# The seventh unit of each cross layer: from one full-precision product to a split product held in PSUM

### Which function is being tuned?

```python
def _cin_forward(x, Ws, bs):          # x: 512 x 32 x 16, float32
    x0 = x; h = x; xs = []
    for i in range(3):
        B, F, E = x0.shape
        G = h.shape[1]                # 32, 64, 64
        z = (x0[:, :, None, :] * h[:, None, :, :]).reshape(B, F * G, E)
        y = relu(einsum('oc,bce->boe', Ws[i], z) + bs[i][None, :, None])
        if i != 2:
            half = y.shape[1] // 2
            x_keep, h = y[:, :half, :], y[:, half:, :]
        else:
            x_keep, h = y, y
        xs.append(x_keep)
    return sum(concatenate(xs, axis=1), axis=2)
e = stack([tbl_f[ids[:, f]] for f in range(32)], axis=1)
z = _cin_forward(e, [W0, W1, W2], [b0, b1, b2])
h = concatenate([z, dense_ctx], axis=1)
h = maximum(h @ W_top1 + b_top1, 0.0)
h = maximum(h @ W_top2 + b_top2, 0.0)
y = h @ W_top3
```

### What was edited?

The seventh unit (k = 6) of layers 1 and 2 has kind D in place of P. A D unit is a split unit: VectorE writes its product to PSUM (`z_psum`, a ring of 2), ScalarE rounds it from there, and VectorE, not GpSimd, subtracts to make the left-over part, after its multiply for the eighth unit. In layer 2 of the last chunk the unit is of kind S, because the MLP's sums use that PSUM. The weights of this unit move from `w_plain` to `w_high` and `w_low`, which are made at the start.

```diff
-KINDS = "PSPSPSPP"
+KINDS = "PSPSPSDP"
 SPLIT_UNITS = [k for k in range(UNITS) if KINDS[k] != "P"]
 PLAIN_UNITS = [k for k in range(UNITS) if KINDS[k] == "P"]
 SPLITS = len(SPLIT_UNITS)
```

### Where does the old version spend its time?

One profiled execution on the slowest core, in us unless ns is written; L12 is line 12 of the kernel. 1 busy time (PEld: TensorE's weight loads), 2 busy tenths in 40 slices (PEclk: granted clock), 3 DMA queues, 4 the chain that ended last, 5 costly groups with the idle time before them and its releaser, 6 DMA issues.

```text
span 536.1 us, 4217 instructions
## 1 busy us (share of the span) xinstructions
PE 496.0 (93%) x1412; PEld 267.2 (50%) x1412; DVE 384.6 (72%) x345; ACT 212.3 (40%) x270; POOL 385.3 (72%) x245
## 2 busy tenths in 40 slices
PE   0138999999999999999999999999999999999998
PEld 0014555555555455555555555555555555555452
DVE  1226779778797887878787978788796779795610
ACT  1212534435353534435353535453443535252303
POOL 6705887979686888879797888787897969555400
PEclk9988999999999999999999999999999999999899
DMA  6697979899796979797998979697979899794000
GB/s 214 154 206 200 200 166 232 161 226 194 195 212 183 215 186 202 184 224 144 244 185 221 201 197 225 172 210 193 208 168 209 166 237 188 183 211 115 1 0 0
DMA packets 51896, 96.95 MB, mean 181 GB/s; under 512 B 5409, under 2 KB 10753, under 8 KB 51874
## 3 DMA queue, kind: packets, MB, share of 16 engines
q1 hardware_dynamic: 47778, 95.62, 79.9%
q0 software_dynamic: 4096, 1.06, 1.7%
HBM read 95.09 MB, written 1.57 MB: 180 GB/s over the span
## 4 chain that ended last, share of the span: by engine, by line
DMA 52%; PE 15%; POOL 12%; DVE 8%; SPq 6%; issue 5%; ACT 1%
DMA xrep<-x_rows 40%; POOL gathered L280 10%; DMA gathered<-table,idx 8%; PE y L476 7%; DVE z_plain L345 4%; SPq L256 3%; DMA x_rows<-gathered 3%; DVE rest_whole L329 2%; POOL rest_parts L287 2%; DVE z_whole L345 1%; PE y L466 1%; SPq L241 1%; PE h L534 1%; PE y L453 1%; PE y L455 1%
## 5 line engine op out<-in xcount | busy, mean ns | idle before, releaser
L476 PE MATMUL y<-z_plain,w_plain 128*128 128x512 f32 x640 | 303.3, 596 | 9.6 <-DVE z_plain L345 9.6
L296 POOL TENSOR_TENSOR z_low<-z_whole,z_high 128x1024 fp32r<-128x1024 f32 x96 | 225.8, 2377 | 66.2 <-ACT z_high L549 66.0
L345 DVE TENSOR_TENSOR z_plain<-xrep,h 128x1024 f32<-128x1024 f32 x160 | 190.4, 1213 | 81.8 <-DMA xrep<-x_rows 47.1
L476 PEld LDWEIGHTS y<-z_plain,w_plain 128*128 128x128 f32 x640 | 121.2, 190 | 105.1 <-issue 89.8
L549 ACT ACTIVATE z_high<-z_whole 128x1024 fp32r<-128x1024 f32 x96 | 101.3, 1055 | 156.2 <-DVE z_whole L345 156.2
L280 POOL DMA_INDIRECT gathered<-table,idx x128 | 130.8, 1022 | 36.9 <-issue 36.6
L345 DVE TENSOR_TENSOR z_whole<-xrep,h 128x1024 f32<-128x1024 f32 x96 | 116.3, 1211 | 0.2 <-POOL z_low L296 0.2
L453 PE MATMUL y<-z_high,w_high 128*128 128x512 f32 x192 | 100.9, 525 | 0.0
L466 PE MATMUL y<-z_low,w_high 128*128 128x512 f32 x192 | 97.7, 590 | 2.3 <-POOL z_low L296 2.3
L439 PE MATMUL y<-z_plain,w_sb 128*128 128x512 f32 x128 | 59.6, 608 | 25.2 <-DVE z_plain L338 25.2
L455 PE MATMUL y<-z_high,w_low 128*128 128x512 f32 x192 | 75.7, 394 | 0.0
(11 more groups left out here) (27 smaller groups left out, 70.7 us busy)
## 6 DMA issues: line engine op xcount, KB each, us to landing
xrep<-x_rows SPq DMA_DIRECT2D x64, 1024.0 KB, 17.8
rot<-x_rows SPq DMA_DIRECT2D x32, 512.0 KB, 5.6
rot<-x_rows SPq DMA_DIRECT2D x16, 256.0 KB, 3.1
gathered<-table,idx POOLq DMA_INDIRECT x128, 8.5
rest_rot<-x_rows SPq DMA_DIRECT2D x16, 128.0 KB, 2.1
w_plain<-w SPq DMA_DIRECT2D x2, 640.0 KB, 7.3
x_rows<-gathered SPq DMA_DIRECT2D x16, 64.0 KB, 2.0
xrep<-top SPq DMA_DIRECT2D x2, 512.0 KB, 8.6
```

Source lines behind the costliest of these rows:

```text
L296: nc.gpsimd.tensor_tensor(out=z_low[:, no % SPLIT_RING, :, :], in0=z_whole[:, whole_no[layer, c, k] % WHOLE_RING, :, :], in1=z_high[:, no ...
L345: return nc.vector.tensor_tensor(out=to, in0=xrep[:, c % 2, UNIT * k:UNIT * (k + 1), :], in1=h[layer - 1][:].unsqueeze(1).to_broadcast([P, ...
L476: last = nc.tensor.matmul(y_of(layer, c)[:], w_plain[layer][:, j, t, :], z_plain[:, no % PLAIN_RING, t, :], start=k + t == 0, stop=False)
```

### How fast was the old version?

| what | value |
|---|---|
| median of 3 runs | 536.05 us |
| the profiled execution's own time, and its span | 537.88 us, 536.1 us |
| TensorE busy | 496.0 us (93%) |
| VectorE busy | 384.6 us (72%) |
| GpSimd busy | 385.3 us (72%) |
| ScalarE busy | 212.3 us (40%) |
| mean DMA rate | 181 GB/s |
| one 128x1024 multiply on VectorE | 1.21 us |
| one 128x1024 left-over part on GpSimd | 2.38 us |
| one 128x1024 rounding on ScalarE | 1.06 us |
| chain that ended last, largest share | DMA `xrep` from DRAM, 40% |

### What happened to the run time?

The kernel now needs 0.5% less time.

The changed kernel takes 534.0 us (median; 530.2 to 539.09), the kernel before, in the same rounds, 537.02 us (532.5 to 540.62): a ratio of 0.995, with an interval of 0.9925 to 0.9974. It is faster, by 3.0 us, about a quarter of the TensorE time that the change saves by its count. Ratios compare executions in the fast state alone and need not be the quotient of the medians.

What follows compares the result with a forecast made beforehand. The prediction took TensorE to bound the steady state, with DMA close behind. From 536 us it took 11 us of TensorE saving and added 6.5 us (transfers and gathers 6, start-up 0.5): about 531.5 us, range 524 to 542 us.

Steps and rivals of the forecast that it cites:

- TensorE bounds the steady state: Between 60 and 450 us TensorE is busy for 388 of 390 us at full clock, with DMA close behind.
- the way to slower: Path from xrep through rest product, gathers, store: 1.2 us more cost 0.6 us in 14 chunks, 543 us; chance of slower 0.28.
- only about 1 us of lead: In the case for slower: all the lead there is to be won against the longer xrep path.
- its main sum: Whole kernel: 536 us less 11 us of TensorE, plus 6.5 us taken back and start-up, about 531.5 us.
- The saving on TensorE: A split unit takes 1.38 us against a plain unit's 1.73: about 0.35 us a unit, 11 us over 32 units.
- transfers and gathers take back 6 us: Part of the 11 us saved is lost, as transfers run hardly ahead and GpSimd's gathers start later: 6 us.
- gathers later by the new subtraction: GpSimd's gathers start later, because the rest product they follow comes after VectorE's new subtraction.
- a slack of 1.1 us: Layer 2's first left-over part is done at about 214.95 us and used at 216.08.
- about 90% busy: VectorE, busy for 318 of 390 us, is brought to about 90% by two subtractions a chunk.
- The subtraction in layer 2 and the rounding on ScalarE: Added per unit: subtraction about 1.21 us, in layer 2 fitting the 2.3 us a chunk xrep wait; ScalarE rounding 1.06 us.

### Why was the prediction right in its direction and wrong in its size?

The forecast was 531.5 us, 4.5 us below the 536 us known then. It came out faster, at 534.0 us, 3.0 us below the kernel before; the time lies in the range of 524 to 542 us.

The main cause of the outcome: the pace is set by a loop over two chunks, from the landing of `xrep` over VectorE's rest product, GpSimd's eight gathers, the store and the `rot` and `xrep` reads to the landing two chunks later (58.4 us in the kernel before), and TensorE has no step in it. Taking 14.7 us of work off TensorE, with nothing added, brought 2.8 us (533.0 us). With gathers and stores issued earlier, on the other hand, the kernel without the change took 535.4 us and the changed one 528.6 us, 6.9 us apart.

The step that failed is "TensorE bounds the steady state", read from 388 of 390 us busy and carried over to the changed kernel. In the kernel before it held for most of the time: of 12 chunks in its trace 9 took 29.18 to 29.20 us, TensorE's own pace. In the changed kernel it did not hold: TensorE could do a chunk in 28.50 us, but only 3 of 12 took that. The loop ran beside it at 29.3 us a chunk in both kernels (the second half of `xrep` landed every 29.27 us before and every 29.33 after), so it took over as the limit as soon as TensorE got faster. The forecast knew this path and put it into the way to slower, with "only about 1 us of lead" to be won; its main sum took TensorE's saving as if nothing else set the pace and put a lump of 6 us against it. The path was visible as a limit: VectorE waited for `xrep` in all 13 chunks of the stretch, and 40% of the chain was that transfer.

The saving on TensorE, 0.35 us a unit or 0.69 us a chunk, was right: chunks without a wait took 29.19 us before and 28.50 us after.

In the sum, the term "transfers and gathers take back 6 us" was too small. Of the 11 us counted, 3 arrived, so 8 were taken back. With gathers and stores earlier 6.9 arrived, so by the totals the loop accounts for about 4 of the 8. Of the other 4, some 2 us (0.14 us in each of 16 chunks) are waits for GpSimd's left-over parts that stay with the loop relieved; what makes up the rest was not isolated, and is within the intervals. In the changed kernel all of it shows as waits of TensorE, most of them for those left-over parts (the weight load's rose from 7.5 to 20.4 us). Giving TensorE two units more before it needs them moved those waits and gained nothing (534.6 us).

The reason given for that term, gathers later by the new subtraction, was wrong. The rest product, VectorE's small one that the gathers follow, ended 6.43 us after the landing of `xrep` was seen before and 6.46 after, because it ended 0.54 us behind GpSimd's running subtraction either way; it shrank from 1.90 to 0.73 us as the new work took the place of its wait. A multiply of the same size, added at that place in the kernel before, cost nothing (536.7 us). The place was right: the forecast gave layer 2's first left-over part a slack of 1.1 us, and there TensorE's longest waits came, up to 1.84 us. So the 6 us was a guess with a wrong reason behind it, and it is partly luck that the forecast came within 2.5 us.

The way to slower, a loop longer by 1.2 us, was sized rightly but had a false premise. A multiply behind the change's own subtraction did lengthen the loop by 1.08 us, and the kernel took 539.7 us, 5.7 us more. VectorE was put at about 90% busy and was at 86% (336.4 of 390 us), because the rest product shrank. The subtraction in layer 2 and the rounding on ScalarE were judged rightly to be hidden: VectorE's waits for `xrep` fell from 30.5 to 16.9 us, and TensorE's matmuls waited for the rounded parts for 0.3 us in 390.

### What carries over to other kernels?

An engine that is 99% busy does not show that it alone sets the pace: look for a chain that closes on itself over several rounds without passing that engine, check that each step starts as the one before it ends, add up one turn, and divide it by its rounds. If it is within 1% of the busy engine's own time, relief of that engine is worth little until the loop is shortened, and then both pay together. Work added ahead of an instruction that is stretched by another engine's access can be free; look at when that instruction ends, not at when it starts.

### What did the runs show of the hardware?

A small VectorE product waits for GpSimd. The 32x512 product with both inputs in SBUF took 1.90 us beside a running GpSimd subtraction, 0.72 us where it started near that one's end, and 0.68 us in the one chunk where none ran. It ended 0.54 to 0.55 us after the subtraction in all 15 other chunks of the kernel before. The 128x1024 multiplies, whose `h` is in PSUM, took 1.21 us beside the same GpSimd instructions. The Trainium skill, GPSIMD Engine Reference, "Key points", says that GpSimd shares its SBUF interfaces with VectorE and that they contend where a VectorE instruction has two SBUF inputs; the trace agrees, and adds that here the VectorE instruction ended only after the whole GpSimd one.

A short halt of TensorE can be followed by a lower clock. In the changed kernel it waited 1.84 us for `z_low` until 244.16 us, and the windows behind it (column before the last two: granted clock) show half clock:

```profile
242.00:244.00 2.00, 0.32 (x1) 0.00 (x0) 1.49 (x2) 0.88 (x1) 2.00 (x1) 1.00 1.07 198
244.00:246.00 2.00, 1.84 (x7) 1.44 (x8) 2.00 (x3) 0.00 (x0) 2.00 (x2) 0.85 1.13 221
246.00:248.00 2.00, 2.00 (x6) 1.60 (x5) 2.00 (x3) 1.06 (x1) 2.00 (x2) 0.50 1.03 196
248.00:250.00 2.00, 2.00 (x7) 1.10 (x5) 0.66 (x1) 1.06 (x1) 2.00 (x2) 0.80 0.62 120
```

0.50 is the lower level, 1.2 GHz of 2.4, and float32r products stood 0.43 us apart there in place of 0.23. The length of the halt alone does not decide it. In the kernel before with two products of its sixth unit left out (533.0 us by the median) a halt as long was followed by full clock (1.00 in each window from 154 to 160 us):

```profile
154.11 0.76 PE L467 MATMUL y<-z_low,w_high 128*128 128x512 f32 x2 [1.85 <-POOL z_low L296]
```

The Trainium skill, TensorE: Matmul & The Clock Gate, "Part 1: The HAM clock gate", gives these two levels; the trace agrees. At one such fall between 60 and 450 us it costs an estimated 1 to 2 us, by the pitches above: some 0.1 us a chunk of the changed kernel's profiled 29.27.
